# Exp times values as one fp32 matmul per head, in place of fp16 and bf16 parts

### What does this kernel compute?

```python
q = split(einsum('btc,oc->bto', query, wq) + bq) * SCALE
k = split(einsum('btc,oc->bto', key, wk) + bk)
v = split(einsum('btc,oc->bto', value, wv) + bv)
attn = softmax(where(valid, q @ k.T, neg_inf))      # valid: causal
o = attn @ v                                        # (128 x 128) times (128 x 16), per head
x = x + tanh(g_xattn) * (o @ wo.T + bo)             # query was layernorm(x), key = value = ctx
# then: x + tanh(g_ffn) * combine(sum over top 2 of p_e * silu(x_norm @ expert_w[e].T + expert_b[e]))
```

### Which lines change?

The transposed exp is copied out of TB once, as fp32 (`e_T`), by ScalarE. The values are held once, as fp32, with a column of ones: 17 columns per head. Each head is one matmul with both operands fp32. The subtraction that made `e_lo`, the bf16 parts of the values and the sum over the three parts are gone; `normalise` multiplies the PSUM result by the reciprocal directly. (`exp_lo` becomes `split_experts`, which only keeps the set-up work of the first pair.)

```diff
-    VC = 3 * HD + 1
+    VC = HD + 1
-        v_part = sb("v_part", [P, 2, H, VC], BF16)
+        v_part = sb("v_part", [P, 2, H, VC])
-        e_hi = sb("e_hi", [P, 2, 4, P], FP16)
-        e_lo = sb("e_lo", [P, 2, 4, P], FP16)
+        e_T = sb("e_T", [P, 2, 4, P])
...
             def transposed_exp(p, u):
                 pe.wait_ge(exp_ready, 8 * p + u + 1)
-                wait(pe, el_ready, 8 * p + u)
+                wait(pe, eh_ready, 8 * p + u)
...
             def times_v(p, u):
-                    pe.wait_ge(v_split, 6 * p + 6)
-                pe.wait_ge(el_ready, 8 * p + u + 1)
+                    pe.wait_ge(v_split, p + 1)
+                pe.wait_ge(eh_ready, 8 * p + u + 1)
...
-                    mm(OB[:, c0:c0 + VC], e_hi[:, u % 2, j, :], v, start=True, stop=False)
-                    last = mm(OB[:, c0:c0 + VC], e_lo[:, u % 2, j, :], v, start=False, stop=True)
+                    last = mm(OB[:, c0:c0 + VC], e_T[:, u % 2, j, :], v, start=True, stop=True)
...
-                nc.scalar.activation(e_hi[:, u % 2, :, :], TB[:, :].rearrange("p (j t) -> p j t", j=4),
+                nc.scalar.activation(e_T[:, u % 2, :, :], TB[:, :].rearrange("p (j t) -> p j t", j=4),
                                      ACT.Copy).then_inc(eh_ready, 1)
...
-            def exp_lo(p, u):
-                dve.wait_ge(eh_ready, 8 * p + u + 1)
-                v.tensor_tensor(e_lo[:, u % 2, :, :], TB[:, :].rearrange("p (j t) -> p j t", j=4),
-                                e_hi[:, u % 2, :, :], ALU.subtract).then_inc(el_ready, 1)
+            def split_experts(p, u):
...
-                v.tensor_reduce(o_sum[:].rearrange("p a h d -> p (a h) d"), ob[:, :, 0:VC - 1].rearrange("p h (k d) -> p h d k", k=3), AX_X,
-                                ALU.add).then_inc(norm_step, 1)
...
-                v.tensor_tensor(o_n[:, s, :, half, :, :], o_sum[:],
+                v.tensor_tensor(o_n[:, s, :, half, :, :], ob[:, :, 0:HD].rearrange("p (a h) d -> p a h d", a=2),
                                 inv_sum[:].unsqueeze(3).broadcast_to([P, 2, 4, HD]), ALU.mult
                                 ).then_inc(norm_ready, 1)
...
             def split_values(p):
                 pool.wait_ge(v_raw_ready, p + 1)
                 wait_alone(pool, pv_done, 8 * p)
-                round_to(v_part[:, :, :, 0:HD], heads(v32[:])).then_inc(v_split, 1)
...
+                g.tensor_tensor(v_part[:, :, :, 0:HD], heads(v_raw[:]),
+                                heads(bv_row[:].unsqueeze(1).broadcast_to([P, 2, C])), ALU.add).then_inc(v_split, 1)
```

More of the change, by code:

```diff
@@ L130, in flamingo_block @@
         v_raw = sb("v_raw", [P, 2, C])
-        v32 = sb("v32", [P, 2, C])
-        v_rest = sb("v_rest", [P, 2, C])
-        v_part = sb("v_part", [P, 2, H, VC], BF16)
+        v_part = sb("v_part", [P, 2, H, VC])
         neg_s = sb("neg_s", [P, 2, 4, P])
@@ L136, in flamingo_block @@
         e_q = sb("e_q", [P, 4, 4, P])
-        e_hi = sb("e_hi", [P, 2, 4, P], FP16)
-        e_lo = sb("e_lo", [P, 2, 4, P], FP16)
+        e_T = sb("e_T", [P, 2, 4, P])
         inv_sum = sb("inv_sum", [P, 2, 4])
-        o_sum = sb("o_sum", [P, 2, 4, HD])
         o_n = sb("o_n", [P, 2, 2, 2, 4, HD])
@@ L227, in flamingo_block @@
         eh_ready = sem("eh_ready")
-        el_ready = sem("el_ready")
         pv_done = sem("pv_done")
@@ L718, in values_out @@
                 act.wait_ge(v_done, p + 1)
-                wait(act, v_split, 6 * p - 5)
+                wait(act, v_split, p)
                 nc.scalar.activation(v_raw[:], G0[:, :].rearrange("p (s c) -> p s c", s=2), ACT.Copy
@@ L895, in normalise @@
                 ob = OB[:, 0:8 * VC].rearrange("p (h c) -> p h c", c=VC)
-                v.reciprocal(inv_sum[:].rearrange("p a h -> p (a h)"), ob[:, :, VC - 1])
-                v.tensor_reduce(o_sum[:].rearrange("p a h d -> p (a h) d"), ob[:, :, 0:VC - 1].rearrange("p h (k d) -> p h d k", k=3), AX_X,
-                                ALU.add).then_inc(norm_step, 1)
+                v.reciprocal(inv_sum[:].rearrange("p a h -> p (a h)"), ob[:, :, VC - 1]).then_inc(norm_step, 1)
                 dve.wait_ge(norm_step, n + 1)
-                v.tensor_tensor(o_n[:, s, :, half, :, :], o_sum[:],
+                v.tensor_tensor(o_n[:, s, :, half, :, :], ob[:, :, 0:HD].rearrange("p (a h) d -> p a h d", a=2),
                                 inv_sum[:].unsqueeze(3).broadcast_to([P, 2, 4, HD]), ALU.mult
@@ L1008, in step @@
                 if on[2]:
-                    exp_lo(p2, 0)
+                    split_experts(p2, 0)
                     row_max(p2, 3)
@@ L1013, in step @@
                 if on[2]:
-                    exp_lo(p2, 1)
+                    split_experts(p2, 1)
                     row_max(p2, 4)
@@ L1021, in step @@
                     row_max(p2, 5)
-                    exp_lo(p2, 2)
+                    split_experts(p2, 2)
                     normalise(p2, 1)
                     row_max(p2, 6)
-                    exp_lo(p2, 3)
+                    split_experts(p2, 3)
                 if on[3]:
@@ L1029, in step @@
                     row_max(p2, 7)
-                    exp_lo(p2, 4)
+                    split_experts(p2, 4)
                 if on[0]:
@@ L1036, in step @@
                     normalise(p2, 3)
-                    exp_lo(p2, 5)
+                    split_experts(p2, 5)
                 if on[3]:
@@ L1041, in step @@
                 if on[2]:
-                    exp_lo(p2, 6)
+                    split_experts(p2, 6)
                     normalise(p2, 5)
@@ L1046, in step @@
                 if on[2]:
-                    exp_lo(p2, 7)
+                    split_experts(p2, 7)
                 if on[3]:
@@ L1136, in split_values @@
             def split_values(p):
-                n = 6 * p
                 pool.wait_ge(v_raw_ready, p + 1)
-                g.tensor_tensor(v32[:], v_raw[:], bv_row[:].unsqueeze(1).broadcast_to([P, 2, C]), ALU.add
-                                ).then_inc(v_split, 1)
-                pool.wait_ge(v_split, n + 1)
                 wait_alone(pool, pv_done, 8 * p)
-                round_to(v_part[:, :, :, 0:HD], heads(v32[:])).then_inc(v_split, 1)
[L1145 to L1154, removed]
+                g.tensor_tensor(v_part[:, :, :, 0:HD], heads(v_raw[:]),
+                                heads(bv_row[:].unsqueeze(1).broadcast_to([P, 2, C])), ALU.add).then_inc(v_split, 1)
             def count_before(p):
```

### What did one profiled run look like?

The page is one execution under the profiler, slowest core; times in us unless marked ns, Lnnn a source line. Parts: engine busy times, 40 slices in busy tenths (PEclk is TensorE's granted clock), DMA queues, the critical chain, the costliest instruction groups (busy, mean ns, idle before and its releaser), DMA issues.

```text
span 1320.4 us, 31753 instructions
## 1 busy us (share of the span) xinstructions
PE 1240.8 (94%) x9176; PEld 1057.5 (80%) x9270; DVE 1037.2 (79%) x3994; ACT 922.8 (70%) x2192; POOL 588.0 (45%) x968
## 2 busy tenths in 40 slices
PE   4899999999999999999999999999999999999986
PEld 3788888888888888888888887888888888888874
DVE  3668778878888878888878888778887888788773
ACT  3677667777777777777678777677776677767653
POOL 4544345544444545445444444454543454444410
PEclk9789899989999989999999999899998999899897
DMA  5100100100000000100110000000010001010000
GB/s 152 38 25 17 33 16 32 32 16 32 32 16 32 32 32 16 32 32 16 32 32 29 18 32 26 22 32 32 16 32 19 28 32 32 16 32 17 9 9 16
DMA packets 39789, 37.78 MB, mean 29 GB/s; under 512 B 3257, under 2 KB 39761, under 8 KB 39761
## 3 DMA queue, kind: packets, MB, share of 16 engines
q1 hardware_dynamic: 39760, 37.43, 9.0%
HBM read 29.02 MB, written 8.39 MB: 28 GB/s over the span
## 4 chain that ended last, share of the span: by engine, by line
PE 82%; issue 8%; DVE 6%; ACT 1%; DVEq 1%; POOL 1%; DMA 0%; SPq 0%; POOLq 0%; ACTq 0%
PE bank L439 22%; PE bank L393 15%; PE bank L379 11%; PE bank L401 10%; PE bank L370 9%; PE bank L361 6%; PE bank L421 2%; PE bank L435 2%; PE bank L503 2%; DVE mix L918 2%; PE bank L422 2%; DVE oT_lo L818 2%; DVE o_sum L897 1%; PE bank L510 1%; DMA w_nat<-in_L_ffn_combine_w_dram 0%
## 5 line engine op out<-in xcount | busy, mean ns | idle before, releaser
L642 ACT ACTIVATE e_q<-neg_s,neg_max 128x128 f32<-128x128 f32 x1024 | 322.3, 393 | 29.3 <-DVE neg_max L873 29.3
L918 DVE SCALAR_TENSOR_TENSOR mix<-act_e,w_tok,mix 128x256 f32<-128x256 f32 x448 | 266.2, 651 | 6.0 <-ACT act_e L659 6.0
L873 DVE CUSTOM_DVE_ANT_0 neg_s<-bank,cst 128x128 f32<-128x128 f32 x1024 | 232.6, 283 | 25.5 <-ACT e_q L642 18.6
L439 PE MATMUL bank<-ew_hi,x2T_hi 128*128 128x512 f32 x512 | 251.3, 491 | 0.0
L880 DVE TENSOR_TENSOR e_lo<-bank,e_hi 128x512 f16<-128x512 f32 x256 | 175.9, 687 | 86.1 <-ACT e_hi L649 84.8
L649 ACT ACTIVATE e_hi<-bank 128x512 f16<-128x512 f32 x256 | 152.6, 596 | 107.6 <-PE bank L401 107.5
L659 ACT ACTIVATE act_e<-bank 128x512 f32<-128x512 f32 x256 | 152.1, 595 | 80.0 <-PE bank L439 79.1
L439 PE MATMUL bank<-ew_hi,x2T_lo 128*128 128x512 f32 x512 | 203.2, 397 | 0.0
L439 PE MATMUL bank<-ew_lo,x2T_hi 128*128 128x512 f32 x512 | 202.2, 395 | 0.0
L393 PE MATMUL bank<-k_hi,q_hi 32*128 32x256 f32 x512 | 170.8, 349 | 2.3 <-POOL q_lo L1133 1.5
L1077 POOL TENSOR_SCALAR k_round<-k 128x512 fp32r<-128x512 f32 x32 | 19.9, 623 | 334.5 <-ACT k L705 334.5
(11 more groups left out here) (139 smaller groups left out, 2835.4 us busy)
## 6 DMA issues: line engine op xcount, KB each, us to landing
x_in<-in_x_dram SPq DMA_DIRECT2D x32, 256.0 KB, 2.7
c_in<-in_ctx_dram SPq DMA_DIRECT2D x32, 256.0 KB, 2.9
x_res<-in_x_dram SPq DMA_DIRECT2D x32, 256.0 KB, 2.9
out_dram<-y SPq DMA_DIRECT2D x32, 256.0 KB, 2.1
w_nat<-in_L_ffn_expert_w_dram SPq DMA_DIRECT2D x8, 256.0 KB, 5.1
w_nat<-in_L_xattn_wq_dram SPq DMA_DIRECT2D x1, 256.0 KB, 5.1
w_nat<-in_L_xattn_wk_dram SPq DMA_DIRECT2D x1, 256.0 KB, 5.4
w_nat<-in_L_xattn_wv_dram SPq DMA_DIRECT2D x1, 256.0 KB, 5.6
```

The costliest lines, as they stand in the source:

```text
L439: last = mm(bank[:, :], l, r, start=False, stop=n == len(terms) - 1)
L642: last = nc.scalar.activation(e_q[:, u % 4, j, :], neg_s[:, u % 2, j, :], ACT.Exp, bias=neg_max[:, u, j:j + 1], scale=-1.0)
L873: last = v.tensor_tensor_reduce(neg_s[:, u % 2, j, :], S[u % 2][:, j * P:(j + 1) * P], causal, -1.0, 3.4e38, ALU.add, ALU.min, accum_out=n ...
L918: ins = v.scalar_tensor_tensor(out=mix[:, s, :], in0=term, scalar=w, in1=mix[:, s, :], op0=ALU.mult, op1=ALU.add)
```

### What were the times without the change?

| | before |
|---|---|
| median time | 1315.4 us |
| the profiled execution's span | 1320.4 us |
| TensorE busy | 1240.8 us (94%), 9176 matmuls |
| TensorE weight loads busy | 1057.5 us (80%) |
| VectorE busy | 1037.2 us (79%) |
| ScalarE busy | 922.8 us (70%) |
| GpSimd busy | 588.0 us (45%) |
| the chain that ended last | TensorE 82%, issue 8%, VectorE 6% |

### Did it help?

The kernel now needs 11.4% more time.

The kernel after takes 1464.1 us (median of two runs, 1458.4 and 1469.9) against 1315.4 us: a ratio of 1.114, with a 95% interval of 1.103 to 1.124. Six more timed runs of it on another chip gave 1470.0 us against 1315.5 us, a ratio of 1.118 (1.114 to 1.122). The change makes the kernel slower by 11 to 12%.

What follows compares the result with a forecast made beforehand. The prediction took TensorE to set the time in the steady state. It summed 1315 us before, plus 174 us for the fp32 product, less 22 us of wait, to 1467 us, and predicted 1460 us, range 1345 to 1570.

Steps and rivals of the forecast that it cites:

- 174 us more for TensorE's product: Exp times values on TensorE: 0.17 us more a head, times 4 heads, 8 units and 32 pairs, 174 us.
- 22 us less for a shorter wait: TensorE's wait for oT_lo, 1.4 us a pair, 44 us over 32 pairs; half of it counted as saved, 22 us.
- The direction: Whole kernel: slower by over 2%, chance 0.83; within 2%, 0.13; faster by over 2%, 0.04.
- the main term: TensorE's fp32 product of exp and values: 0.22 us a head, 0.17 us more than before, 174 us in all.
- the relief: Work removed from VectorE and GpSimd buys at most TensorE's wait for oT_lo, 44 us; 22 us counted.
- two loads of 0.11 us for each head: Each head's fp32 product on TensorE needs both parts of the weights, so two transpose-like loads, 0.22 us a head.
- at 17 or 49 columns only the load is paid: TensorE's products per head: with 17 or 49 columns to stream, the weight load sets the time; fp32 loses the fast load.
- VectorE's mixture work ahead of `oT_lo` stays: Reason given for counting 22 of 44 us: VectorE still does this work before oT_lo, so half the wait remains.

### Why the prediction of 1460 us came out, and which of its terms did not

The prediction summed 174 us more for TensorE's product and 22 us less for a shorter wait, which makes 1467 us; it said 1460 us, without a reason for the 7 us, with a range of 1345 to 1570, and the time is 1464.1 us. The direction and the main term held: TensorE's product is the cost. That the number came so close is luck. Both terms of the sum erred to the same side, 18 us too much for the product and 21 us too little for the relief, and a term that was not in the sum, the clock (34 us here), made up for most of it. In the text below, scaled times are span times mean granted clock of one profiled execution, a rough estimate of its time at full clock.

- **The main cause.** The slowdown is TensorE's fp32 product. Four heads took 0.20 us as eight matmuls on fp16 weights and take 0.81 us as four fp32 ones, 0.61 us more, and TensorE is the engine that sets the pace. With 256 such units that is 156 us. With all else as in the kernel after and only that product changed (two matmuls per head on one fp16 copy of the exp and one bf16 copy of the values) the kernel took 1231.1 us in place of 1464.1 us.
- **Two weight loads per head.** The prediction assumed that fp32 takes two loads of 0.11 us for each head, 0.22 us. The trace has 2048 loads and 2048 matmuls for 1024 heads, and 0.20 us a head. With one fp32r matmul per head, where the page has 1024 of each, four heads took 0.45 us and the kernel 1299.4 us. So the term of 174 us should have been 156 us, right in kind and 12% too large. Values and weights changed their type together, so that the load sets the 0.10 us, and not the type of the values, is inferred: from the fp32 transposes at 0.11 us, and from 49 columns, which cost no more than 17.
- **What the Trainium skill says of it.** The Trainium skill, page "TensorE: Matmul & The Clock Gate", section "Weight-path perf modes — Fast Weight Load (FWL) and DoubleRow", says that the fast weight load is on when there are 128 weights and their type is not FP32. The trace agrees, with matmuls on fp16 weights 0.025 us apart and fp32 ones 0.10 us apart. The Trainium skill, page "FP8 and Floating Point Precision", section "TensorE Precision Notes", says that true FP32 makes four passes. The trace shows two matmul records for each head, and no run here shows whether each of them makes two passes.
- **The columns.** The prediction held that at 17 or 49 columns only the load is paid. At full clock that is so: with 49 fp32 columns four heads took 0.82 us against 0.81 us. But it left out what the columns do to the clock.
- **The clock was no term of the sum.** This is the step that the prediction lacked. With 17 fp32 columns the granted clock fell from 0.945 to 0.927; half-clock stretches such as 708.0 to 711.4 us (clock 0.53) recur. Scaled by the clock, the profiled executions are 1248 us before and 1350 us after, 102 us apart, where the spans are 136 us apart. So about 34 us of the loss against the kernel before is clock. On the second chip, where the clock fell from 0.953 to 0.918 by the medians of its executions, the same working gives about 58 of 154 us, so the size of this term is known only roughly. Against the kernel with the fp16 product (1205 us scaled, 1227.3 us span) it is about 84 of 229 us. With 49 columns, and 0.82 us for four heads, the clock was 0.965 and the kernel took 1402.4 us, 68 us less than the 1470.0 us with 17 on another chip, and 70 us less than 17 columns with VectorE's old work put back took on the same chip (1472.7 us). With 17 columns laid 49 apart it took 1480.2 us, so the addresses are not the reason.
- **The relief was sized too small.** The prediction counted half of the 44 us that TensorE waited for `oT_lo`, the low part of the transposed attention output, which VectorE writes. The whole wait went, about 43 us by the scaled times of the kernel before and of the one with the fp16 product. That kernel also gained about 50 us by the clock: in the kernel before, each of the nine stretches at half clock between 100 and 1150 us came right behind such a wait (one of 10.2 us at 655.7 us, behind a wait of 1.37 us), and the kernel without the wait has none there. No run brings the wait back with the fp16 product as it is there, so that the wait is what lowers the clock is likely but not shown. The reason given for counting half, that VectorE's mixture work ahead of `oT_lo` stays, did not hold.
- **Whose relief it was.** With the fp32 product in place, VectorE's subtraction and sum put back left the time at 1472.7 us, and TensorE still did not wait for it. So TensorE's longer turn is enough to end the wait. The fp16 product shows that with VectorE's work removed the wait goes with a short turn too. In the kernel as changed both causes are there, and the wait can be saved only once.

In the scaled times, the sum with the measured terms is 1248 + 156 - 43 = 1361 us, against 1350 us measured, and the measured clock of 0.927 turns the 1350 us into the 1456 us of span. No run explains the 11 us between; the scaling is rough.

Still open is why 17 fp32 columns lower the clock and 49 do not, while 17 bf16 columns on fp16 weights left it at 1.00 between 450 and 850 us. The runs show that with fp32 it hangs on the columns streamed, and no run varied their number further. Transfers are not enough as a reason: with 49 columns a stretch with a DMA share of 0.48 (566.5 to 569.9 us) is at full clock.

### What carries over to other kernels?

Cost a small matmul by its weight load first, and the load by its type and number: here a head cost 0.05 us in two matmuls on fp16 weights, 0.11 us in one fp32r matmul and 0.20 us in one fp32 matmul, of which the compiled program makes two. Less work on the helper engines is worth the wait that it ends on the engine that sets the pace (43 us here), and what the clock gives back with it (50 us with the fp16 product, nothing with the fp32 one). Moving work from a VectorE at 79% to a TensorE at 94% lost here, as it saved at most that and cost 156 us. Put the granted clock into the sum as a term of its own, even if only as a range, and compare kernels by span times clock as well as by time.

### What did the runs show of the hardware that was not expected?

- Streaming more columns made the kernel faster: 49 columns per fp32 matmul in place of 17, of which 32 are not used, took 1402.4 us against 1470.0 us (and 1472.7 us on the same chip, with idle work on VectorE). Four heads take 0.82 or 0.81 us at full clock; the granted clock is 0.965 against 0.915.
- A TensorE that is busy without a gap can stand on either side: between 450 and 850 us it is busy for 400.00 of 400 us at a clock of 1.00 with the fp16 product, and for 400.00 of 400 us at 0.93 with the fp32 one. Its busy share doesn't foretell its clock. The kernel before, with 15 us of gaps in the same window, had 0.97.
- The falls of the clock in the kernel before stand behind waits of 1.37 us on TensorE: every stretch at half clock between 100 and 1150 us (nine, of 3.4 or 10.2 us) comes right behind one, though most such waits have none behind them.
- One fp32 matmul of the source is two weight loads and two matmuls in the trace (2048 for 1024 heads), one fp32r matmul is one of each (1024). Four fp32 transposes are four matmuls in the timeline.
